# Attention and feed-forward kernel: four steps of its opening put in another order

### Which function is being tuned?

```python
x = x + xattn(layernorm(x), ctx, Wq, bq, Wkv, bkv, Wo, bo)   # 32 query heads, 8 key/value heads of 128
x = x + layernorm(x) @ (W * mask).T                         # x, ctx: 32 sequences x 64 x 512, fp32
# xattn: q, k, v by projection; per sequence and head softmax(q k^T / sqrt(128)) v; then @ Wo + bo
```

### Which lines change?

ScalarE takes the first square root ahead of Wk's high part. Wk's first low part goes from GpSimd to VectorE, and GpSimd's first work waits for VectorE's two context tiles instead of for the normalised x. The first keys wait for one context tile at a time. The second group's x is loaded ahead of its context tiles, turned behind the fourth query product, and its high and low parts are formed before the first scores, which now wait for them.

```diff
 # SyncE
             load_first()
-            load_ctx(1, (0, 1))
             load_x(1)
-            load_ctx(1, (2, 3))
+            load_ctx(1)
 # GpSimd
-            wk_part(0)
-            pool.wait_ge(xn_done, NT)
+            pool.wait_ge(ctx_ready, 2)
             ctx_parts(0, (2, 3))
 # ScalarE
+            roots(0)
             wk_hi_part(0)
-            roots(0)
             ctx_hi_parts(0)
...
             q_hi_part(0, 3)
+            xT_hi_parts(1)
             vT_part(0)
             low_scores_out(0, 0)
             v_hi_part(0)
             low_scores_out(0, 1)
-            xT_hi_parts(1)
 # VectorE
             normed(0)
+            dve.wait_ge(wk_hi_done, 1)
+            nc.vector.tensor_tensor(wkv_lo[:, 0, :, :], wkv_stage[:, 0, :, :], f32(wkv_hi[:, 0, :, :]),
+                                    ALU.subtract).then_inc(wk_ready, 1)
...
             q_lo_part(0, 3)
+            xT_lo_parts(1)
             turn_scores(0, 0)
             v_lo_part(0)
             turn_scores(0, 1)
-            xT_lo_parts(1)
 # TensorE
-                    if first_scores and j >= 2:
-                        pe.wait_ge(scores_out, 2 * (j - 1))
...
+            def proj_first_k():
+
+                for k in range(KT):
+                    pe.wait_ge(ctx_ready, max(2, k + 1))
+                    for i, (w, c) in enumerate(((wkv_hi, cT_hi), (wkv_hi, cT_lo), (wkv_lo, cT_hi))):
+                        mm = nc.tensor.matmul(bank(B_K), w[:, 0, k, :], c[:, k, 0:GT], start=(k == 0 and i == 0),
+                                              stop=(k == KT - 1 and i == 2))
+                mm.then_inc(k_mm, 1)
...
             pe.wait_ge(wk_ready, 1)
-            pe.wait_ge(ctx_ready, KT)
-            proj_k(0)
+            proj_first_k()
...
             proj_q(0, 3)
+            turn_x(1)
             pe.wait_ge(wv_ready, 1)
             pe.wait_ge(q_ready, 1)
             proj_v(0)
             pe.wait_ge(q_ready, GQ)
+            pe.wait_ge(xT_ready, 2 * NT)
             scores(0)
             turn_v(0)
             scores(1)
-            turn_x(1, first_scores=True)
```

More of the change, by code:

```diff
@@ L844, in product, with turn_x @@
                 return mm
-            def turn_x(r, last_y=None, first_scores=False):
+            def turn_x(r, last_y=None):
                 for j in range(NT):
```

### Where does the old version spend its time?

The page is one execution under the profiler, slowest core; times in us unless marked ns, Lnnn a source line. Parts: engine busy times, 40 slices in busy tenths (PEclk is TensorE's granted clock), DMA queues, the critical chain, the costliest instruction groups (busy, mean ns, idle before and its releaser), DMA issues.

```text
span 1120.2 us, 15375 instructions
## 1 busy us (share of the span) xinstructions
PE 1075.8 (96%) x5568; PEld 898.9 (80%) x5568; DVE 798.8 (71%) x1366; ACT 546.0 (49%) x1060; POOL 245.3 (22%) x198
## 2 busy tenths in 40 slices
PE   5899999999999999978999999999999999997898
PEld 4778888888888888867788888888888888886787
DVE  6876666677676666697878676666667676668884
ACT  4564646454453646445554544645454544544410
POOL 3360404031130404032143120404030120403000
PEclk9999999999999999998999999999999999999999
DMA  6530302011020203002532020302011030201024
GB/s 206 179 94 1 94 0 82 12 42 52 0 94 0 94 0 137 13 11 85 170 113 95 1 94 0 94 0 94 0 47 47 0 94 0 84 0 39 1 75 150
DMA packets 49894, 66.93 MB, mean 60 GB/s; under 512 B 4176, under 2 KB 22096, under 8 KB 49872
## 3 DMA queue, kind: packets, MB, share of 16 engines
q1 hardware_dynamic: 49872, 66.64, 18.2%
HBM read 60.34 MB, written 6.29 MB: 59 GB/s over the span
## 4 chain that ended last, share of the span: by engine, by line
PE 86%; DVE 10%; ACT 2%; issue 1%; DMA 1%; POOL 0%; SPq 0%; ACTq 0%; DVEq 0%
PE ps L843 74%; PE ps L886 5%; PE ps L897 4%; PE ps L855 1%; PE ps L877 1%; DVE scoresT L675 1%; DVE probs L678 1%; DVE stats L611 1%; DVE probs L704 1%; DVE x_stage L640 1%; DMA wkv_stage<-wkv 1%; DVE row_max L680 1%; DVE acc L730 1%; DVE o_lo L594 0%; DVE q_lo L595 0%
## 5 line engine op out<-in xcount | busy, mean ns | idle before, releaser
L303 POOL TENSOR_TENSOR wo_lo<-wo_stage,wo_hi 128x512 fp32r<-128x512 f32 x64 | 81.3, 1303 | 682.3 <-ACT wo_hi L382 682.3
L843 PE MATMUL ps<-xT_hi,wq_hi 128*128 128x512 f32 x512 | 203.1, 397 | 1.8 <-DVE k_both L595 1.8
L843 PE MATMUL ps<-wo_hi,o_hi 128*128 128x512 f32 x512 | 199.9, 390 | 1.3 <-DVE o_lo L594 1.3
L843 PE MATMUL ps<-wo_lo,o_hi 128*128 128x512 f32 x512 | 199.8, 390 | 0.0
L843 PE MATMUL ps<-xT_lo,wq_hi 128*128 128x512 f32 x512 | 199.6, 390 | 0.0
L843 PE MATMUL ps<-wo_hi,o_lo 128*128 128x512 f32 x512 | 199.3, 389 | 0.0
L843 PE MATMUL ps<-xT_hi,wq_lo 128*128 128x512 f32 x512 | 199.2, 389 | 0.0
L595 DVE SCALAR_TENSOR_TENSOR q_lo<-ps,bias_now,q_hi 128x512 fp32r<-128x512 f32 x128 | 95.5, 750 | 133.6 <-ACT q_hi L382 133.5
L675 DVE TENSOR_TENSOR scoresT<-ps,scoresT 64x512 f32<-64x512 f32 x128 | 87.9, 687 | 93.4 <-ACT scoresT L382 91.4
L382 ACT ACTIVATE q_hi<-ps,bias_now 128x512 fp32r<-128x512 f32 x128 | 88.0, 689 | 117.9 <-PE ps L843 117.9
L843 PEld LDWEIGHTS ps<-xT_hi,wq_hi 128*128 128x128 f32 x512 | 96.2, 188 | 24.9 <-DVE k_both L595 2.0
(11 more groups left out here) (90 smaller groups left out, 1882.5 us busy)
## 6 DMA issues: line engine op xcount, KB each, us to landing
wo_stage<-wo SPq DMA_DIRECT2D x16, 1024.0 KB, 5.4
wq_stage<-wq SPq DMA_DIRECT2D x15, 1024.0 KB, 5.7
wkv_stage<-wkv SPq DMA_DIRECT2D x32, 256.0 KB, 5.0
acc<-x SPq DMA_DIRECT2D x4, 1024.0 KB, 5.7
x_stage<-x SPq DMA_DIRECT2D x3, 1024.0 KB, 7.0
wo_stage<-ctxT SPq DMA_DIRECT2D x8, 256.0 KB, 6.8
ctx_stage<-ctxT SPq DMA_DIRECT2D x8, 256.0 KB, 3.7
out<-acc SPq DMA_DIRECT2D x2, 1024.0 KB, 5.2
```

Source lines behind the costliest of these rows:

```text
L303: return nc.gpsimd.tensor_tensor(lo, stage, f32(hi), ALU.subtract)
L843: mm = nc.tensor.matmul(o, a, b, start=(3 * n + i == 0), stop=(3 * n + i == last))
```

### How long did it take before?

| what | value |
|---|---|
| median of three runs | 1122.41 us |
| profiled execution, its own time / span in the profile | 1122.0 / 1120.2 us |
| TensorE busy | 1075.8 us (96%) |
| VectorE busy | 798.8 us (71%) |
| ScalarE busy | 546.0 us (49%) |
| GpSimd busy | 245.3 us (22%) |
| TensorE busy, 17 to 34 us / 34 to 40 us / 40 to 54 us | 17.00 / 3.32 / 12.88 us |
| granted clock in the same stretches | 1.00 / 0.97 / 0.89 |

### What was predicted before the run?

TensorE was taken to bound the kernel from about 66 us on, so the opening counts by how it moves the second group's scores: -2.4 + 3.65 - 1.1 = about 0.1 us, giving 1122.0 us, range 1119.6 to 1124.3.

### Did it help?

New time over old: 0.9978, so close to no change.

The changed kernel took 1119.52 us (median of 13 runs, 1119.09 to 1122.31) against 1122.02 us before (13 runs): a ratio of 0.9978, 95% interval 0.9969 to 0.9988, or 2.5 us less. The forecast was 1122.0 us, no change, with a range of 1119.6 to 1124.3. The profiled execution took 1119.22 us; its span is 1117.3 us (before 1120.2).

What follows compares the result with a forecast made beforehand.

Steps and rivals of the forecast that it cites:

- queries earlier: Opening: queries begin near 17.4 instead of 19.8 us, a gain of about 2.4 us.
- sixteen turns ahead of the scores: Before the first scores: the second x's turns, priced at 3.65 us from the first group, now stand ahead.
- xT_lo out of the softmax: First softmax: VectorE no longer spends 2.48 us on xT_lo between maxima and shift; 1.1 us back.
- perhaps a microsecond: Beside the softmax: an earlier load of the residual leaves less work there, worth perhaps a microsecond.
- the swap: Behind the first scores: ScalarE's swap of the maxima, 0.94 us, then lies open and limits the gain.
- the table load: First softmax: ScalarE's load of the exponential's table, 1.28 us, then lies open and limits the gain.
- VectorE's wait of 1.41 us for the root: Opening: taking the root first removes most of VectorE's 1.41 us wait.
- 0.65 for Wk's low part: Opening: forming Wk's low part costs VectorE 0.65 us back.
- VectorE's two context tiles end near 13.2 us: Opening: with the root first and Wk's low part on VectorE, its two context tiles end near 13.2 us.
- three last matmuls behind GpSimd's tiles: Opening: GpSimd's tiles end near 16.6 us, keys on tiles 0 to 2 done, only three matmuls left before queries.

### Why was the prediction wrong?

The forecast was no change, 1122.0 us, on the sum -2.4 us (queries earlier) + 3.65 (sixteen turns ahead of the scores) - 1.1 (xT_lo out of the softmax) = +0.1; measured were 1119.52 us, a ratio of 0.9978 (0.9969 to 0.9988), just below the range.

**The step that failed is the price of the moved turns.** 3.65 us was taken from the first sixteen turns, which open TensorE's work. Their starts lie 0.21 to 0.24 us apart. Behind the fourth query product, with TensorE busy without a break since 10.23 us, sixteen such turns took 1.75 us in the chain, 0.11 us apart. The price was too high by 1.9 us, and with the right one the sum is -1.8. The same instruction on the same shape runs at two paces, and the one at the start of the kernel is half as fast. The kernel before had shown the right price already: in their old place behind the first scores, twelve of these very turns took 1.49 us.

```profile
35.83 1.49 PE L855 MATMUL ps<-ident,x_stage 128*128 128x128 f32 x12
```

**A term left out of the sum was most of the rest.** VectorE's sum of the row sums and its scaling of the probabilities share 43 to 52 us with GpSimd's additions to the residual. The forecast gave this "perhaps a microsecond" and left it out of the sum. The scaling went from 3.02 to 1.92 us, and the sum of the row sums from 0.83 to 0.98. With GpSimd's additions held back until after the scaling, the scaling took 1.29 us and the sum 0.19. The Trainium skill, "SBUF — State Buffer", section "Who interferes with whom", says that a VectorE instruction with two SBUF inputs contends with a GpSimd instruction that reads SBUF; this trace agrees, with 1.92 against 1.29 us. With the measured sizes the terms make up the difference of the two traces: -2.8 (queries), +1.9 (first scores, behind the turns), -1.1 (exponentials) and -1.0 (up to the second group's scores) are -2.9 us.

**What was right, and what was luck.** The exponentials came 2.3 us behind the maxima, as reckoned from the swap (0.94) and the table load (1.28) that then lay open. The queries began at 17.06 us (forecast 17.4, before 19.83), but not by the path that was told. The forecast saved VectorE's wait of 1.41 us for the root, paid 0.65 for Wk's low part, and had VectorE's two context tiles end near 13.2 us; from 14.48 before, these two terms give 13.7 at best. They ended at 13.25: VectorE's first square also fell from 1.03 to 0.16 us, with GpSimd's low part of Wk no longer beside it. The forecast does not name this term, and no run changed it alone. And the queries did not wait for three last matmuls behind GpSimd's tiles (forecast to end near 16.6 us): these ended at 15.88, before TensorE reached the last tile, and the row of twelve keys from 13.53 us set the start.

**The main cause of the gain is the opening: the first keys directly behind the turning of the first x, at 13.53 instead of 16.99 us, with the second x loaded early enough that VectorE does not give it back.** With the opening and the load in their new places, but the second x still turned behind the first scores, the kernel took 1119.47 us (0.9972), all of the gain. The opening without the moved load took 1121.94 us (1.0004): the second x then held VectorE up for 2.24 us, and the first scores waited for a query's low part. The moved turn without the opening took 1122.30 us (1.0000). It costs 1.7 us ahead of the scores and gives back 1.1 behind the maxima and about 1 in the scaling, and so it is close to neutral. In the trace of that kernel six of the first keys also ran at half pace, which cost some 1.3 us, so its time alone could hide a small gain; but with the opening in place the kernel took 1119.47 us without the moved turn and 1119.52 us with it.

**Keys by tile are worth more than the wait they take away.** With the keys waiting for all four context tiles, and all else changed, the kernel took 1122.62 us (1.0003), 3 us more. At full pace the later start would make some 1.6 us of it. The rest is pace: behind a gap of 2.11 us eight keys started 0.43 us apart. With the gap filled by six useless matmuls every key started 0.23 us apart, and the kernel took 1121.42 us. No term of the forecast held this pace. How much of the 2.5 us it makes is not shown: the kernel before has a gap of 1.29 us ahead of its keys too, yet in its trace they ran at full pace, and all twelve took 2.84 us where they took 3.53 in the changed kernel's trace.

What stays open: the opening alone still brought the second group's scores 1.35 us forward in its profiled execution, which took 1120.75 us, the least of its 11 runs, but its median shows no gain. The other executions have no trace. The falls of the clock told of below could be the reason, but this was not shown; for the same reason the trace's 2.9 us and the medians' 2.5 us need not be the same thing.

### What carries over to other kernels?

Take the price of an instruction from a row in which the engine was as busy as it will be in the new place, not from the kernel's first rows; here the old place of the same turns had it. When a start is moved earlier, look at what lands later: here a load in the wrong order ate the whole gain. A closed gap on TensorE can be worth more than its length, and one profiled execution can't settle 2 us when executions differ by as much.

### What did the runs show of the hardware?

The pace of the opening is that of the lower clock, though the view of stretches gives a granted clock of 1.00 there. In the changed kernel's trace TensorE starts matmuls of 512 columns 0.43 us apart at 14.1 to 15.0 us, and 0.23 us apart after that. The 0.43 appears again from 39.9 to 42.0 us, where the record does show 0.50, or 1.2 of 2.4 GHz, behind 4.19 us of idleness (us, busy us, granted clock, DMA share, GB/s):

```profile
37.00:39.30 2.30, 0.00 (x0) 0.90 1.03 301
39.30:41.00 1.70, 1.69 (x4) 0.50 1.01 363
41.00:42.00 1.00, 1.00 (x3) 0.50 0.92 358
```

So at the start of these executions the starts of the instructions tell the clock, and the record does not. The Trainium skill, "TensorE: Matmul & The Clock Gate", Part 1, says that the throttled state is the default and that activity releases it; the opening's rows agree, with 0.43 us and then 0.23.

Falls of the clock elsewhere move the traces by about 2 us. In the two traces the kernels are 2.9 us apart up to 486 us (VectorE's reciprocal of the fifteenth group's row sums starts at 486.8 and 483.9). At 544 to 548 us the clock fell in the kernel before and not in the changed one, and near the end it was the other way round. Kernel before, then the changed one:

```profile
544.00:548.00 4.00, 2.89 (x14) 0.59 0.85 286
...
1050.00:1052.00 2.00, 2.00 (x18) 1.00 0.00 0
```

```profile
540.00:544.00 4.00, 2.42 (x19) 1.00 0.75 259
544.00:548.00 4.00, 4.00 (x36) 1.00 0.56 154
...
1050.00:1052.00 2.00, 1.79 (x18) 0.50 0.00 0
```

VectorE's last addition to the residual of the steps starts at 1047.66 us, 4.99 earlier than before (1052.65), and the end is 2.9 us earlier: the changed kernel gave 2 us back at the end. The profiled execution of the opening with the moved load, but without the moved turn, had neither fall; it took 1116.52 us where its median is 1119.47. Its two fastest executions have a mean granted clock of 0.992, the six others 0.989 to 0.991. Of all eight traces, the five in which the second group's scores start at 62.43 us or later show a fall at 540 to 552 us, and the three in which they start by 60.86 us show none there. So an earlier start may also decide whether this fall comes; with one trace of each kernel that is not shown.
